# Mask products of the whole TensorE array per tile, half-batch normalisation and key blocks moved between engines, and new issue orders, in a two-layer gated cross-attention and mixture-of-experts kernel

### What does this kernel compute?

```python
def attention(q_in, ctx, mask, Wq, bq, Wk, bk, Wv, bv, Wo, bo):    # layer 0; layer 1 alike
    q, k, v = heads(q_in @ Wq.T + bq), heads(ctx @ Wk.T + bk), heads(ctx @ Wv.T + bv)
    scores = q @ k.T / sqrt(8)
    scores = where(mask == 0, -inf, scores)          # -1e20 in layer 1
    return merge(softmax(scores) @ v) @ Wo.T + bo

x = x + tanh(g_xattn[0]) * attention(layernorm(x), ctx, mask_if1, ...)
x = x + tanh(g_ffn[0])   * experts_choose(layernorm(x))   # 8 experts, each takes its 256 best tokens
x = x + tanh(g_xattn[1]) * attention(layernorm(x), ctx, mask_ik0, ...)
x = x + tanh(g_ffn[1])   * shared_and_top4_of_16(layernorm(x))
```

### What was edited?

Each tile's mask product now uses all 128 rows of the array (the matrix of ones has only rows 64 to 95 set, the other mask rows meet zeros) and is issued right behind that tile's key product; the mask is loaded once, into 32 partitions. The second half of batch 0 is normalised by GpSimd (LA:0:1) and the first key block is built by VectorE (KR:0:0). GpSimd builds key block b only after the halving of batch b-1. The first part of the weights is asked for by ScalarE's queue instead of SyncE's. The orders of all four engines are new. The diff, with the orders cut:

```diff
@@ the orders, their beginnings and the tail of "tensor"
     "tensor": """
-        ID:4:10 LN:0:0 K:0:0 ID:6:3 Q:0:0 ID:6:2 LN:0:1 SM:0:0 Q:0:1 V:0:0 SM:1:0 LN:0:2 WR:0:0 Q:0:2 NT:0:0
-        S:0:0 SH:0:0 SM:0:1 SU:0:0 PV:0:0 WR:1:0 SM:1:1 OX:0:0 LN:0:3 O:0:0 NT:0:1 S:0:1 SH:0:1 Q:0:3 LN:0:4
-        SU:0:1 SM:0:2 PV:0:1 PR:0:0 SM:1:2 OX:0:1 O:0:1 NT:0:2 S:0:2 SH:0:2 Q:0:4 LN:1:0 SU:0:2 SM:0:3 PR:1:0
 ...
+        ID:4:10 LN:0:0 K:0:0 ID:7:3 Q:0:0 ID:6:3 ID:6:2 LN:0:1 SM:0:0 Q:0:1 SM:1:0 SM:2:0 WR:0:0 SM:3:0 LN:0:2
+        V:0:0 Q:0:2 NT:0:0 S:0:0 SH:0:0 WR:1:0 SM:0:1 SM:1:1 SU:0:0 PV:0:0 SM:3:1 SM:2:1 OX:0:0 LN:0:3 O:0:0
+        NT:0:1 S:0:1 SH:0:1 Q:0:3 LN:0:4 SU:0:1 SM:0:2 SM:1:2 PV:0:1 PR:0:0 SM:2:2 SM:3:2 OX:0:1 O:0:1 NT:0:2
 ...
+        ID:7:2 WR:3:0 LN:2:0 V:1:0 XT2:0:1 SM:4:0 LN:2:1 ST:1:0 NT:1:0 SM:4:1 SH:1:0 ST:1:1 NT:1:1 SU:1:0 PV:1:0
+        SH:1:1 RX:0:0 O:1:0 SU:1:1 PV:1:1 RX:0:1 O:1:1 LN:3:0 ID:0:12 UP1:0:0 LN:3:1 UP1:1:0 TG:0:0 UP1:2:0
+        SG:0:0 UP1:3:0 SG:1:0 UP1:4:0 SG:2:0 DN1:0:0 UP1:0:1 UP1:1:1 DN1:1:0 SG:3:0 TG:0:1 UP1:3:1 DN1:4:0
 ...
     "vector": """
-        LS:0:0 SC:0:0 TH:0:0 LS:0:1 K:0:0 M0:0:0 LA:0:1 LS:0:2 SM:0:0 SM:1:0 SM:2:0 WR:0:0 SM:3:0 NM:0:0 LS:0:3
-        M0:0:2 M0:0:1 V:0:0 SM:0:1 SM:1:1 LS:0:4 WR:1:0 WG:0:0 SM:2:1 SM:3:1 NM:0:1 LS:1:0 R0:0:0 RM:0:0 M0:0:3
 ...
+        LS:0:0 SC:0:0 TH:0:0 LS:0:1 K:0:0 M0:0:0 KR:0:0 LS:0:2 SM:0:0 SM:1:0 SM:2:0 WR:0:0 SM:3:0 M0:0:1 NM:0:0
+        LS:0:3 NT:0:0 M0:0:3 V:0:0 SM:0:1 WR:1:0 SM:1:1 LS:0:4 WG:0:0 SM:3:1 SM:2:1 NM:0:1 LS:1:0 R0:0:0 RM:0:0
 ...
     "gpsimd": """
-        LA:0:0 CM:0:0 BO:0:0 C4:0:0 KR:0:0 KH:0:0 LA:0:2 WO:0:0 XB:0:0 KR:0:1 KR:0:2 LA:0:3 KR:0:3 XB:0:1 LA:0:4
-        WO:1:0 WD:0:0 XB:0:2 LA:1:0 PX:0:0 XB:0:3 PX:0:1 PX:0:3 PX:0:2 KH:1:0""",
+        LA:0:0 CM:0:0 BO:0:0 LA:0:1 C4:0:0 LA:0:2 XB:0:0 KH:0:0 KR:0:1 WO:0:0 LA:0:3 WO:1:0 KR:0:2 LA:0:4 XB:0:1
+        LA:1:0 PX:0:0 XB:0:2 WD:0:0 XB:0:3 KR:0:3 PX:0:2 PX:0:1 PX:0:3 KH:1:0""",
@@ -438,15 +437,14 @@
                 sp.dma_start(XBT[:, S * b:S * b + S], x_t[b]).then_inc(xt_in[b], 16)
 
             rows(0)
-            weights_part(EARLY)
             rows(1)
-            sp.dma_start(mask0[64:128, 0:S], mask_t0[:, 0:S]).then_inc(mask_in[0], 16)
+            sp.dma_start(mask0[64:96, 0:S], mask_t0[:, 0:S]).then_inc(mask_in[0], 16)
             weights_part(MASKING)
             rows(2)
             weights_part(VALUES)
             weights_part(PROJECT)
             raw_rows(0)
-            sp.dma_start(mask0[64:128, S:], mask_t0[:, S:]).then_inc(mask_in[1], 16)
+            sp.dma_start(mask0[64:96, S:], mask_t0[:, S:]).then_inc(mask_in[1], 16)
             rows(3)
             sp.dma_start(wup[:].rearrange("p g f -> p (g f)"), w_up).then_inc(up_in, 16)
             sp.dma_start(bup[:], b_up).then_inc(bup_in, 16)
@@ -528,6 +526,9 @@
                 elif name == "LA":
                     normalise_less(a, b)
                 elif name == "KR":
+                    if b:
+
+                        pool.wait_ge(nm_done, nm_at[(0, b - 1)] + 1)
                     key_rows(pool, b)
                 elif name == "KH" and a == 0:
                     key_heads(pool)
@@ -550,6 +551,7 @@
 
         @block.scalar
         def _(act):
+            act.dma_start(W[:, W_PARTS[EARLY]:W_PARTS[EARLY + 1]], w0).then_inc(w_in[EARLY], 16)
             act.preload_act_table_set("natural_log_exp_and_others")
             act.wait_ge(small_set, 1)
 
@@ -783,38 +785,28 @@
                 is_read(pe, TP, "LN", 0, u)
                 fill(PQ)(pe.matmul(bank[PQ][:, 0:128 * UNITS[u][2]], w("wq0"), XT[:, unit_cols(u)], start=True, stop=True))
 
-            def scores_for_max(pair, b):
-
-                if pair == 0:
-                    pe.wait_ge(kr_done[b], 1)
-                pe.wait_ge(qr_done[next(u for u in range(len(UNITS)) if UNITS[u][0] == b and
-                                        UNITS[u][1] <= 2 * pair < UNITS[u][1] + UNITS[u][2])], 1)
-                parts = (2 * pair, 2 * pair + 1)
-                for part in parts:
-                    may_fill(pe, SM_BANKS[part % 2], "SM", b, part)
+            def scores_for_max(part, b):
+
+                if part < TB:
+                    k = SM_BANKS[part % 2]
+                    pe.wait_ge(qr_done[next(u for u in range(len(UNITS)) if UNITS[u][0] == b and
+                                            UNITS[u][1] <= part < UNITS[u][1] + UNITS[u][2])], 1)
+                    if part == 0:
+                        pe.wait_ge(kr_done[b], 1)
                     at = 128 * near_tile(b, part)
-                    pe.matmul(bank[SM_BANKS[part % 2]][:], QR[:, at:at + 128], KR[:, b, :], start=True, stop=False,
-                              skip_group_check=True)
-                if pair == 0:
-                    pe.wait_ge(mask_done[(0, b)], 1)
+                    rows, masks, keys_of = QR[:, at:at + 128], shift[0][:, b, 128 * part:128 * part + 128], KR[:, b, :]
+                else:
+                    k = MAX1[b]
+                    pe.wait_ge(xr1_done[b], 1)
+                    pe.wait_ge(kr1_done, 1)
+                    t = slice(128 * b, 128 * b + 128)
+                    rows, masks, keys_of = XR1[:, t], shift[1][:, 0, t], KR1[:]
+                may_fill(pe, k, "SM", b, part)
+                pe.matmul(bank[k][:], rows, keys_of, start=True, stop=False)
+                if part in (0, TB):
+                    pe.wait_ge(mask_done[(0, b) if part < TB else (1, 0)], 1)
                     pe.wait_ge(w_in[MASKING], 16)
-
-                for i, part in enumerate(parts):
-                    r = slice(64 + 32 * i, 96 + 32 * i)
-                    fill(SM_BANKS[i])(pe.matmul(bank[SM_BANKS[i]][:], shift[0][r, b, 128 * part:128 * part + 128],
-                                                w16("mask_rows")[r, :], start=False, stop=True,
-                                                tile_position=(64 + 32 * i, 0), skip_group_check=True))
-
-            def scores_for_max1(b):
-
-                k, t = MAX1[b], slice(128 * b, 128 * b + 128)
-                pe.wait_ge(xr1_done[b], 1)
-                pe.wait_ge(kr1_done, 1)
-                may_fill(pe, k, "SM", b, TB)
-                pe.matmul(bank[k][:], XR1[:, t], KR1[:], start=True, stop=False)
-                pe.wait_ge(mask_done[(1, 0)], 1)
-                pe.wait_ge(w_in[MASKING], 16)
-                fill(k)(pe.matmul(bank[k][:], shift[1][:, 0, t], w16("mask_rows"), start=False, stop=True))
+                fill(k)(pe.matmul(bank[k][:], masks, w16("mask_rows"), start=False, stop=True))
 
             def turn_max(layer, b):
                 k = TURN1[b] if layer else TP
@@ -1210,9 +1200,8 @@
 
                 dve.wait_ge(zeros_done, 1)
                 dve.wait_ge(mask_in[2 if layer else min(b, 1)], 16)
-                r = slice(64, 96 if layer else 128)
-                source = mask1[r, :] if layer else mask0[r, S * b:S * b + S]
-                dve.tensor_scalar(shift[layer][r, b, :], source, 0.0, MASKED, ALU.is_equal, ALU.mult)\
+                source = mask1[64:96, :] if layer else mask0[64:96, S * b:S * b + S]
+                dve.tensor_scalar(shift[layer][64:96, b, :], source, 0.0, MASKED, ALU.is_equal, ALU.mult)\
                     .then_inc(mask_done[(layer, b)], 1)
 
             def maxima(part, b):
@@ -1567,8 +1556,7 @@
     thresholds = NG_OWN * group + NG_OWN - 1
     band = np.arange(240)[None, :]
     h, k = np.arange(H * SK) // SK, np.arange(H * SK) % SK
-
-    key_rows = ((p >= 64) & (p % SK == k)).astype(f32)
+    key_rows = (p - 64 == k).astype(f32)
     max_rows = -(p // 2 == h).astype(f32)
     parts = {
         "wq0": np.asarray(L0_xattn_Wq).T, "wk0": np.asarray(L0_xattn_Wk).T, "wv0": np.asarray(L0_xattn_Wv).T,
@@ -1593,7 +1581,7 @@
         "headcol4": (p // DK % HC == c[:, :HC]).astype(f32),
         "headcol": (p // DK == c[:, :H]).astype(f32),
         "ones_blk": (p // SK == c[:, :HC * DK] // DK).astype(f32),
-        "mask_rows": bits16(key_rows), "shift_rows": bits16(2.0 * (p < 96) * key_rows + max_rows), "max_rows": bits16(max_rows),
+        "mask_rows": bits16(key_rows), "shift_rows": bits16(2.0 * key_rows + max_rows), "max_rows": bits16(max_rows),
         "ident16": bits16(p == c),
         "gate_rows": bits16((p < 3 * R1) & (p % R1 == np.arange(R1 * EH) // EH)),
     }
@@ -1634,7 +1622,7 @@
         for name, (b, j, n) in zip(("x0a", "x0b", "x1", "x2", "x3"), UNITS):
             given[name] = tiles[:, TB * b + j:TB * b + j + n].reshape(128, n * D)
         given["x_t"] = rows.reshape(B, S, D).transpose(0, 2, 1)
-        given["mask_t0"] = np.tile(mask0[blocks].reshape(B * S, SK).T, (2, 1))
+        given["mask_t0"] = mask0[blocks].reshape(B * S, SK).T
         given["mask_t1"] = mask1[core].T
         weights = np.concatenate([own.get(n, parts.get(n)) for n in W_COLS], 1)
         for n in range(len(W_PARTS) - 1):
```

(48 more changed lines are left out.)

### Where does the old version spend its time?

One profiled execution on the slowest core, in us unless ns is written; L12 is line 12 of the kernel. 1 busy time (PEld: TensorE's weight loads), 2 busy tenths in 40 slices (PEclk: granted clock), 3 DMA queues, 4 the chain that ended last, 5 costly groups with the idle time before them and its releaser, 6 DMA issues.

```text
span 108.0 us, 1965 instructions; the slowest of 8 cores (106.4 to 108.0 us)
## 1 busy us (share of the span) xinstructions
PE 99.6 (92%) x634; PEld 63.4 (59%) x634; DVE 73.8 (68%) x256; ACT 58.6 (54%) x139; POOL 26.0 (24%) x53
## 2 busy tenths in 40 slices
PE   5996966999999999999999699999999999899991
PEld 2252622236552754365658398887896876478890
DVE  3479699579679975877789285788677507756241
ACT  4224424574587248904887979900886355773220
POOL 6196693006999400000000042003000000000000
PEclk9999996699999999999999999999999999999999
DMA  2989999999900000000000000000000000000000
GB/s 66 237 199 274 206 334 335 387 333 238 314 34 0 0 0 0 9 0 0 0 0 0 6 0 3 0 0 0 0 0 6 0 0 0 0 6 0 0 24 27
DMA packets 3498, 8.21 MB, mean 76 GB/s; under 512 B 544, under 2 KB 1472, under 8 KB 3360
## 3 DMA queue, kind: packets, MB, share of 16 engines
q1 hardware_dynamic: 3488, 8.08, 26.3%
HBM read 7.95 MB, written 0.13 MB: 75 GB/s over the span
## 4 chain that ended last, share of the span: by engine, by line
PE 77%; ACT 7%; DVE 6%; DMA 3%; issue 3%; POOL 2%; POOLq 0%; DVEq 0%; ACTq 0%
PE bank L1023 10%; PE bank L840 5%; PE bank L887 5%; PE bank L1068 4%; PE bank L1095 4%; PE bank L849 4%; PE bank L796 4%; PE bank L1006 4%; PE bank L922 3%; PE bank L1040 3%; PE bank L911 3%; PE bank L898 3%; DMA X<-in_x0a 3%; PE bank L778 3%; PE bank L784 2%
## 5 line engine op out<-in xcount | busy, mean ns | idle before, releaser
L1223 DVE TENSOR_REDUCE mx<-bank 128x16 f32<-128x512 f32 x18 | 11.8, 686 | 5.1 <-PE bank L804 3.4
L1023 PE MATMUL bank<-wdn,MID 128*128 128x256 f32 (+1 forms) x48 | 11.3, 382 | 0.0
L1040 PE MATMUL bank<-idle 128*128 128x512 bf16 x32 | 10.1, 459 | 1.1 <-POOL idle L496 1.1
L1023 PEld LDWEIGHTS bank<-wdn,MID 128*128 128x128 f32 (+1 forms) x48 | 8.8, 190 | 1.3 <-issue 0.2
L606 ACT ACTIVATE PT<-bank 128x512 f32<-128x512 f32 x16 | 8.3, 604 | 2.2 <-PE bank L849 2.2
L597 ACT ACTIVATE shift<-bank 32x512 bf16<-32x512 bf16 (+1 forms) x6 | 2.9, 480 | 11.6 <-PE bank L828 11.6
L380 POOL TENSOR_SCALAR PX<-P 128x512 f32<-128x512 f32 x4 | 2.6, 654 | 27.2 <-DVE P L1290 27.1
L493 POOL TENSOR_SCALAR XN<-X,less_mean,rstd 128x128 f32<-128x128 f32 x16 | 7.0, 447 | 7.8 <-issue 6.7
L1305 DVE SCALAR_TENSOR_TENSOR beats<-PRW,P,W 128x256 bf16<-128x256 f32 x16 | 6.7, 478 | 0.7 <-ACT PRW L680 0.7
L1006 PE MATMUL bank<-XT,wup 128*128 128x256 f32 (+1 forms) x24 | 6.4, 386 | 0.6 <-ACT MID L628 0.6
L887 PE MATMUL bank<-PT,W 128*32 128x512 f32 (+1 forms) x48 | 6.7, 497 | 0.0
(11 more groups left out here) (193 smaller groups left out, 216.8 us busy)
## 6 DMA issues: line engine op xcount, KB each, us to landing
XBT<-in_x_t SPq DMA_DIRECT2D x4, 256.0 KB, 9.8
wdn<-in_w_down SPq DMA_DIRECT2D x1, 1024.0 KB, 14.5
W<-in_w SPq DMA_DIRECT2D x1, 848.0 KB, 10.7
X<-in_x SPq DMA_DIRECT2D x3, 256.0 KB, 9.0
wup<-in_w_up SPq DMA_DIRECT2D x1, 682.0 KB, 10.1
wdn<-in_w_dn SPq DMA_DIRECT2D x1, 576.0 KB, 16.4
wup<-in_w_up SPq DMA_DIRECT2D x1, 576.0 KB, 17.3
TAB<-in_mask_t SPq DMA_DIRECT2D x1, 384.0 KB, 9.1
```

The lines of the kernel that those rows point to most:

```text
L1023: ins = pe.matmul(bank[k][:, 2 * D * (g % 2):2 * D * (g % 2) + 2 * D], MID[0:rows_in, NF * g + f, 128 * j:128 * j + 128], wdn[0:rows_in, f ...
L1040: pe.matmul(bank[k][:], idle[:, 0:128], idle[:], start=True, stop=True)
L1223: dve.tensor_reduce(mx[:, at, :], bank[k][:].rearrange("p (h k) -> p h k", h=H), AX_X, ALU.max)\
```

### How fast was the old version?

| what | value |
|---|---|
| median of 3 runs | 109.11 us |
| profiled execution, its own time | 109.78 us |
| its span on the slowest core | 108.0 us (cores 106.4 to 108.0) |
| TensorE busy | 99.6 us (92%) |
| VectorE / ScalarE / GpSimd busy | 73.8 / 58.6 / 26.0 us |
| share of the chain that ended last on TensorE | 77% |
| first product for the maxima starts | 10.03 us |
| two normalisations of the first half-batch on GpSimd (start 5.19) | 0.88 us |
| halving of batch 1 on VectorE (start 26.84) | 0.28 us |
| first transposed scores (S:0:0) start | 17.52 us |
| mask transfer for batches 1 to 3, issued at 5.16 us | 384 KB, 9.1 us to landing |
| twelve products of zeros (ID:0:12), then the turn LN:3:0 | start 90.63 us, then 93.22 us |

### Did it help?

Slower: a run takes 0.56% more time than it did.

| | before | after |
|---|---|---|
| time, median of 20 runs each | 109.43 us | 110.11 us |
| ratio to the kernel before | | 1.0056, 95% interval 1.0035 to 1.0077 |
| profiled execution, its own time | 109.78 us | 110.17 us |
| longest span of the 8 cores in it | 108.0 us | 108.0 us |
| shortest span in it | 106.4 us | 105.8 us |

The change made the kernel 0.6% slower; 106.1 us was forecast. The device time is the longest core's span and a remainder outside all spans: 1.80 us before (44 runs beside the experiments), 2.16 us after.

What follows compares the result with a forecast made beforehand. It took TensorE, busy almost all the time from the first scores at 17.52 us, as the bound: 109.1 - 2.4 (earlier scores) - 1.2 (clock) + 0.8 (mask products) = 106.3, less 0.2 for small waits: 106.1 us, range 104.3 to 108.1 us.

Steps and rivals of the forecast that it cites:

- First products 1 us sooner: At the start: with GpSimd normalising the second half-batch, products for the maxima start about 1 us sooner than 10.03 us.
- the forecast 0.9 us: First batch: GpSimd's two normalisations of the second half-batch, expected to take about 0.9 us; VectorE's took 1.97 us.
- The halving at about 0.28 us instead of 1.93 us: Ahead of batch 0's scores: the halving takes about 0.28 us, not 1.93 us, since GpSimd's key blocks now wait for it.
- not 2.4 us: First batch's scores: expected at about 15.1 us instead of 17.52 us, 2.4 us sooner, lasting to the end.
- this delay at the mask conversion and the head keys: Ahead of the first scores: halving behind a mask conversion, scores waiting for GpSimd's head keys; so not all 2.7 us free.
- 1.2 us of clock given back: TensorE around the first scores: a product for the values fills the idle gap, returning 1.2 of about 1.4 us lost.
- 0.8 us for the whole-array mask products: Eight pairs of mask products at 0.46 us instead of 0.32 us: up to 1.1 us added, about 0.8 us counted.
- The later orders at 0: Engine orders after the first batch's start: put at 0 us, neither gain nor loss.
- The twelve idle products, named as a risk: Twelve idle TensorE products behind the last turn of tile 0: a small risk, within the later orders put at 0.
- The way to slower that the forecast named: Halving delayed, scores no sooner, clock drops, mask and idle products cost 1.2 us: 110.3 us; slower by over 1%: 0.06.

### Why was the prediction wrong?

The forecast was 106.1 us, 3 us faster; the kernel became 0.6% slower (110.11 us against 109.43 us, ratio 1.0035 to 1.0077). **The main cause is a move that the forecast gave no price at all: asking for the first 277 KB of weights by ScalarE's queue.** With that one move undone, the changed kernel took 108.17 us, 0.9888 of the kernel before; and added alone to the kernel before it made that slower, 1.0048. The second cause is VectorE held up beside GpSimd in the expert choice: with that undone too the kernel took 107.66 us, 0.9819.

- **First products 1 us sooner: wrong.** The sum took the landing of the first rows as given. The weights' transfer now starts with the rows' at 0.72 us instead of 0.45 us behind it, and the rows' statistics start at 4.41 us in the mean of the cores instead of 3.48 us. The products for the maxima start at 9.77 us on a core that does not lag, 0.23 us later than before, so the second half-batch's faster way only paid for the later rows. That way itself was 0.87 us shorter (6.26 us from the statistics to these products before, 5.39 us after), although GpSimd's two normalisations took 1.38 us and not the forecast 0.9 us. The Trainium skill, "DMA: Bandwidth & Descriptors", section "Issuing engines are not separate DMA queues", says that transfers from different engines interleave on the same 16 DMA engines and that only issue time is saved. The trace agrees: on the slowest cores the rows took 4.0 us instead of 2.9 us, and the weights, issued 0.45 us sooner, landed no sooner.

- **The halving at about 0.28 us instead of 1.93 us: right.** It took 0.23 us with the key block behind it. The scores of batch 0 started 1.05 us sooner on a core that does not lag, not 2.4 us. The 1 us at the start was missing, and TensorE itself was then the last to be ready: the halving was done at 14.97 us, but the products for the values (0.89 us) and the next queries (0.98 us) held TensorE until 15.58 us. The forecast had looked for this delay at the mask conversion and the head keys (done at 14.71 and 14.43 us). By batch 1 the lead was 1.81 us.

- **1.2 us of clock given back: right in its place, wrong in the sum.** TensorE is busy 4.99 of the 5 us from 15 to 20 us on a core that does not lag, and the lowered clock at 17 us, which only two of the eight cores had shown, is gone on all. But it came back earlier. TensorE idled for 2.1 us ahead of the first turn on the core where the rows were latest, and its granted clock was at the lower level from 7.5 to 10.5 us. A second core ran three products of zeros there in 1.49 us instead of 0.81 us. These two cores' spans were 108.0 and 107.4 us while the six others had about 106.1 us, and the slowest core sets the time. The share of cores more than 1.2 us over the core median was 0.28 after and 0.03 with the queue move undone; with it undone the longest core fell by 1.9 us and the median core by only 0.65 us.

- **0.8 us for the whole-array mask products: wrong, they cost nothing.** Alone in the kernel before they gave 0.9968 (0.9929 to 1.0007). The pair did take 0.45 us instead of 0.32 us, but the products behind it took 0.93 us instead of 1.12 us. Over a stretch of 28.7 us with four such pairs the two kernels differ by 0.05 us, so the 0.32 us was no price of the pair by itself.

- **The later orders at 0: wrong, they gave the lead back.** On cores that do not lag the lead of 1.8 us at 48 us was 2.4 us at 57 us and 0.2 us at 80 us. In the choice of tokens VectorE's counts are the chain. The new order puts a 9-column operation right behind the one that releases GpSimd's head keys; it took 1.00 us instead of 0.23 us. Moved back, it took 0.23 us and the changed kernel 109.27 us (0.9926); the same order in the kernel before brought the 1.00 us there, with 110.46 us (1.0056). That is 0.5 us of the 2.2 us given back. The largest part, 1.1 us, is seen in the trace only and was not tried by itself: one more up-projection (0.4 us) stands between the ranks and the first count, and TensorE waits 0.7 us there for ScalarE to read out a bank. A last 0.5 us, behind the second count, has no cause found. The twelve idle products, named as a risk, cost nothing that shows: from the first turn of layer 1 to the end it was 26.2 us before and 26.1 us after.

- **Of the 0.7 us between the medians, 0.36 us lies outside all spans** (device time less longest span, 1.80 us before and 2.16 us after). It stayed with the queue put back (2.15 us) and went with VectorE's order put back (1.81 us), but that order in the kernel before gave only 1.89 us. What makes it is open.

The way to slower that the forecast named (the halving waits or meets the head keys, the clock drops as before, mask and idle products cost 1.2 us: 110.3 us) came near 110.11 us by luck. The scores did start no sooner on the slowest core (17.77 us against 17.52 us), but because of the late rows and the clock at 7.5 us; the halving was not held up, and the mask and idle products cost nothing that shows. The range, 104.3 to 108.1 us, would have held the kernel with both causes undone, and even its ratio of 0.9819 is a gain of 2 us, not 3.

### What carries over to other kernels?

A transfer that the start of the chain waits for should have the DMA engines to itself: here a second transfer that began at the same moment made it 1 us longer, and this became 2 us on the longest core where TensorE ran out of filler and its clock fell. Read every core's span, not the profiled one alone: a gain on the median core is only seen if no core is left lagging. When an order is changed, look at what each short VectorE operation now stands beside on GpSimd, since 0.2 us can become the length of GpSimd's instruction (0.23 us became 1.00 us beside one of 1.05 us).

### What did the runs show of the hardware?

- VectorE held up until GpSimd's tensor-by-tensor product ends, three times: the halving (1.93 us for 0.23 us), two normalisations (1.97 us for two) and the 9-column operation (1.00 us for 0.23 us, ending at 71.43 us with GpSimd's at 71.41 us). The counts, which write their accumulator out, kept 0.74 us beside it. It goes the other way too: the second of GpSimd's two normalisations took 0.95 us instead of 0.44 us beside VectorE's key block. The Trainium skill, "SBUF — State Buffer", section "Who interferes with whom", says that an operation of VectorE with two inputs in SBUF, or in a mode with two ports, contends with GpSimd for a shared port pair, that in a two-port mode whoever comes first holds it for the whole instruction while the other is fully blocked, and that the form of tensor_scalar that also writes its accumulator is no such case. These rows agree; in which mode VectorE's operations ran, no run here shows.
- The lowered clock strikes single cores: of 8 cores with the same program and rows landing 0.7 us apart, two fell behind by over 1.2 us. How long TensorE had idled did not decide it: after 1.42 us one core kept its pace, after 1.17 us another did not. On that one the granted clock's column said 1.00, and only the length of like products (1.49 us for 0.81 us) showed the slow pace.
- Two products of 32 rows of the array side by side (0.32 us) saved nothing against two of 128 rows (0.45 us): the eight products behind them took 1.12 us instead of 0.93 us, and the 28.7 us with four pairs were equal within 0.05 us.
